# A selective scan over 32 batches: which engine multiplies six of sixteen states with C, in place of five

### What does this kernel compute?

```python
def step(h, inp):
    d_t, u_t, b_t, c_t = inp
    dA = jnp.exp(d_t[..., None] * A)
    h = h * dA + (d_t * u_t)[..., None] * b_t[:, None, :]
    y_t = jnp.einsum('bdn,bn->bd', h, c_t)
    return (h, y_t)
```

### What was edited?

Six states in place of five are GpSimd's, in each direction. They stand two or three apart, in place of three. The number of products with B, of scans and of additions stays the same.

```diff
         UN = 2 * NS
         LP = L + 1
-        POOL_N = [n for n in range(NS - 2) if n % 3 == 1]
+        POOL_N = [1, 3, 6, 8, 11, 13]
         NP = len(POOL_N)
         ND = NS - NP
         RING = 4
```

### What did one profiled run look like?

The page is one execution under the profiler, slowest core; times in us unless marked ns, Lnnn a source line. Parts: engine busy times, 40 slices in busy tenths (PEclk is TensorE's granted clock), DMA queues, the critical chain, the costliest instruction groups (busy, mean ns, idle before and its releaser), DMA issues. The chain is left out here.

```text
span 3286.0 us, 43602 instructions
## 1 busy us (share of the span) xinstructions
PE 3043.1 (93%) x10960; PEld 1886.9 (57%) x10960; DVE 2768.2 (84%) x2242; ACT 2229.8 (68%) x5704; POOL 2783.9 (85%) x1264
## 2 busy tenths in 40 slices
PE   6899999999999999999999999999999986799998
PEld 4555555555555555655555555655555543466665
DVE  2999999999999999999999999999999997722222
ACT  4777777877877777777777777777777764022222
POOL 3999999999999999999999999999999994733333
PEclk8998999999999999999999999999999998899999
DMA  5233333333333333333333333333333334011111
GB/s 179 104 119 125 130 129 129 129 129 128 118 125 119 129 129 129 128 129 129 128 115 125 116 121 125 121 128 129 129 129 122 119 119 126 15 52 57 56 54 44
DMA packets 63395, 375.20 MB, mean 114 GB/s; under 512 B 8790, under 2 KB 33936, under 8 KB 46544
## 3 DMA queue, kind: packets, MB, share of 16 engines
q1 hardware_dynamic: 54736, 351.26, 30.7%
q0 software_dynamic: 8512, 22.42, 2.3%
HBM read 342.98 MB, written 30.68 MB: 114 GB/s over the span
## 5 line engine op out<-in xcount | busy, mean ns | idle before, releaser
L525 POOL TENSOR_TENSOR dbu_s<-rows_bc,du 128x1644 f32<-128x1644 f32 x512 | 1727.3, 3388 | 35.5 <-POOL hp L537 26.5
L753 ACT ACTIVATE da_ps<-delta,a_neg 128x274 f32<-128x274 f32 x3072 | 1340.8, 479 | 395.8 <-DVE hc L1078 309.1
L1067 DVE TENSOR_TENSOR_SCAN da_ps<-da_ps,dbu_s 128x825 f32<-128x825 f32 x704 | 1314.3, 1867 | 61.0 <-ACT da_ps L753 60.9
L914 PE MATMUL y_ps<-hc,ident 128*128 128x512 f32 (+1 forms) x2816 | 1167.6, 546 | 62.6 <-DVE hc L1078 62.6
L914 PEld LDWEIGHTS y_ps<-hc,ident 128*128 128x128 f32 x2816 | 536.7, 200 | 559.1 <-issue 418.0
L1078 DVE TENSOR_TENSOR hc<-da_ps,rows_bc 128x822 f32<-128x822 f32 x704 | 714.3, 1015 | 75.0 <-PE y_ps L914 2.8
L1067 DVE TENSOR_TENSOR_SCAN dbu_s<-da_ps,dbu_s 128x825 f32<-128x825 f32 x320 | 597.4, 1867 | 13.8 <-ACT da_ps L753 13.8
L537 POOL TENSOR_TENSOR hp<-dbu_s,rows_bc 128x822 f32<-128x822 f32 x320 | 570.0, 1781 | 35.3 <-DVE dbu_s L1067 35.3
L909 PE MATMUL y_ps<-hp,ident 128*128 128x512 f32 (+1 forms) x1280 | 504.4, 516 | 0.0
L909 PEld LDWEIGHTS y_ps<-hp,ident 128*128 128x128 f32 x1280 | 249.7, 195 | 209.6 <-issue 166.1
L584 POOL DMA_INDIRECT out<-o_s,idx_u x76 | 75.0, 987 | 251.7 <-DVE o_s L1181 247.4
(11 more groups left out here) (145 smaller groups left out, 2930.0 us busy)
## 6 DMA issues: line engine op xcount, KB each, us to landing
rows_bc<-bc_rows SPq DMA_DIRECT2D x128, 2192.0 KB, 9.0
xt<-in_patches SPq DMA_DIRECT2D x32, 591.0 KB, 3.7
h<-h_s SPq DMA_DIRECT2D x32, 222.8 KB
xh<-h SPq DMA_DIRECT2D x32, 222.8 KB
rows_bc<-in_w SPq DMA_DIRECT2D x2, 3072.0 KB, 16.9
rows<-xh SPq DMA_DIRECT2D x32, 148.5 KB
rows<-xh SPq DMA_DIRECT2D x32, 147.0 KB
rows<-xh SPq DMA_DIRECT2D x32, 115.5 KB
```

The lines of the kernel that those rows point to most:

```text
L525: gp.tensor_tensor(dbu_s[:, s:s + 2, :, 1:LP], b_all[k][:, n:n + 2, :].unsqueeze(2).to_broadcast([128, 2, J, L]), du[:, k, :, :].unsqueeze ...
L753: e = act.activation(da_ps[:, u % 2, LP * j + 1:LP * j + LP], delta[:, k, j, :], ACT.Exp, scale=a_neg[:, J * k + j, n:n + 1])
L914: mm = pe.matmul(y_ps[:, a:b], ident[:, :], hc[:, (dve_units(0, u) + 2 * ND * p) % RING, a:b], start=False, stop=last)
L1067: dve.tensor_tensor_scan(o, a, b, 0.0, ALU.mult, ALU.add).then_inc(scan_ok, 1)
```

### What were the times without the change?

| | before |
|---|---|
| median of three runs | 3288.4 us (3287.98 to 3290.31) |
| profiled execution, its own time | 3289.2 us |
| its span in the trace | 3286.0 us |
| TensorE busy | 3043.1 us (93%) |
| VectorE busy | 2768.2 us (84%) |
| GpSimd busy | 2783.9 us (85%) |
| ScalarE busy | 2229.8 us (68%) |

### Faster or slower?

The kernel now needs 1.4% more time.

The changed kernel takes 3334.14 us (3333.46 to 3336.14, four runs) beside 3289.36 us before in the same session: 1.0141 times, 95% interval 1.0125 to 1.0157, or 45 us more. The profiled execution's span is 3332.1 us (3286.0 before).

A forecast was written before the change was run, and what follows sets the result against it. GpSimd was taken to become the bound: 84.9 us a batch with its short pauses, up to 86.8 with all others. Growth of 2.0 us over 32 batches gave 3288 + 64 = 3352 us, range 3322 to 3388 us.

The forecast's parts named there:

- The direction and the mechanism: Scan stage: GpSimd, given two more products with C a batch, becomes the bound; slower by over 0.2% has chance 0.88.
- VectorE's saving: Scan stage, VectorE: two products with C fewer, 1.015 us each, relieve it of 2.0 us a batch.
- One step of the path: Scan stage, VectorE: its saving of 2.0 us a batch turns into waiting for products with B.
- the pauses for ScalarE's delta and for the scans: GpSimd's waits, 14.3 and 7.9 us, together 1.9 us a batch, should mostly go; if all stay, a batch needs 86.8 us.
- its own short pauses: GpSimd: a product with B waits for the product with C just before it; 1.0 us a batch, taken as 1.4.
- The prediction's sum: Scan stage: a batch grows by 1.6 to 3.5 us; 2.0 us taken, over 32 batches 64 us.
- The length of a batch before: Scan stage: 192 products with B, sixteen a batch, make twelve batches of about 83.3 us in 1000 us.
- its need after the change: GpSimd, a batch: 79.9 us busy plus 3.6 us makes 83.5 us; with 1.4 us of short pauses, 84.9 us.
- The way to the other side: GpSimd's pauses hide more slack, VectorE's 2.0 us a batch is kept whole: 3223 us; faster by over 0.2%, chance 0.07.

### Why was the prediction right, and where its size was off?

**The direction and the mechanism were right.** The forecast was that two more products a batch make GpSimd the last to finish, so that VectorE's saving turns into waiting. In the changed kernel GpSimd is busy for 979.36 of 1000 us, with no wait over 0.2 us. The main cause of the 45 us is GpSimd's load. With an idle time of TensorE filled by matmuls that nobody reads (why is said below), moving state 1 of each direction from VectorE to GpSimd, and nothing else, took the time from 3286.6 to 3334.8 us. With the same filler and GpSimd's twelve products with C cut by a third (1.79 to 1.25 us each, 6.4 us a batch), the same order of work took 3213.4 us in place of 3334.8.

**One step of the path was wrong.** The prediction let VectorE wait for GpSimd's products with B. It waits for those for 1.6 us of 1000 alone. It waits at the gating (21.0 us), for which TensorE must first add GpSimd's products with C (TensorE waits 29.8 us for them), and for ScalarE's exponentials (33.6 us; 6.1 us with TensorE's idle time filled).

**GpSimd's waits went, as forecast.** The prediction let the pauses for ScalarE's delta and for the scans (1.9 us a batch) disappear for the most part once GpSimd came last, and kept its own short pauses, at 1.4 us. After the change the first are gone; the second are 16.2 us in 11.7 batches, 1.4 us. Their dependence on odd states was also borne out: with six odd states there were 113 pauses in place of 74 in 1000 us, and the time was 3357.3 us; with six even states there were none, and it was 3316.1 us.

**The size was 64 us, measured 45.** The prediction's sum made a batch 1.6 us longer if all the pauses for delta and for the scans go and 3.5 us longer if none does, and it took 2.0 us, so it let 0.4 us of them stay. That is the mis-sized term: none of them stayed, and a batch grew by 1.6 us, from 84.1 to 85.7. Over 32 batches this is 13 of the 19 us. The rest lies at the ends: after the change the first gating comes 0.9 us earlier than before it, and the last batch, which prepares no other, is 2.3 us shorter, so that only the 30 batches between them grow.

**A second error cancelled.** The length of a batch before was taken as 1000 / 12 = 83.3 us from a count of products that cut off the ends of the stretch; from one gating to the next it is 84.1 us. So the stretch held 11.9 batches, GpSimd's busy time was 80.6 us a batch (958.68 / 11.9) and not 79.9, and its need after the change 80.6 + 3.6 + 1.4 = 85.6 us and not 84.9; measured are 85.7. The batch before and the batch after were both about 0.8 us too short, so their difference hardly suffered. That was luck.

**What was missing is TensorE's clock.** The prediction took the two full engines, VectorE and GpSimd, for the only limits. There is a chain beside them: TensorE waits for ScalarE's copy of z in front of the transposes of unit 24, its granted clock is then at 0.50 (1.2 GHz), its matmuls of delta come late, ScalarE waits for them, and VectorE for ScalarE's exponentials. Before the change the wait is 1.83 us in most batches. Behind it 10 us had clocks of 0.50 and 0.51 in a batch of 84.7 us, whose mean clock is 0.94, and 5 us had 0.66 in a batch of 83.0 us with a mean of 0.98; VectorE and GpSimd were busy equally long in both to within 1 us. With five states at the new places GpSimd was no more loaded than before the change, but the wait was 3.25 us, batches took 84.5, 86.2 or 89.5 us at mean clocks of 0.98, 0.96 and 0.92, and the kernel 3357.5 us. With the idle time filled by unread matmuls it took 3286.6 us, so that loss was the clock's. The Trainium skill, "TensorE: Matmul & The Clock Gate", section "HAM oscillation — how this bites in real kernels", describes a matmul loop in which a DMA wait in every tile brings the clock down every time. The traces agree in part: with GpSimd's products a third shorter the clock was at 0.50 in the 5 us behind the wait of 3.25 us in every batch from the third on, but in the changed kernel a wait of 2.90 us (at 1332 us) was followed by 10 us at 1.00.

**The clock did not set the time of the changed kernel.** There this chain lies just beneath GpSimd's queue. The idle time filled alone gained nothing (3334.8 us beside 3334.1), and shorter products of GpSimd alone gained only 20 us (3314.5). Both together gained 121 us. The two limits stand 0.6 us a batch apart (85.74 and 85.15 us), so shorter products alone gain no more than that, and the clock alone gains nothing. That the limit which the prediction left out came out the lower of the two was luck as well: with five states at the new places it took 86.4 us a batch.

**The way to the other side was real, but shut.** The prediction's strongest counter-case was VectorE's relief kept whole, 3223 us. With GpSimd's products shortened by leaving out a third of each, and the idle time filled, the time was 3213.4 us; five states at the new places take 3286.6 us with the idle time filled, so VectorE's relief is worth about what was said (73 us, forecast 65) where GpSimd is not in its way.

What stays open: why the wait in front of the transposes is longer with the new places. By the code, TensorE has one addition less to do ahead of unit 24 with the new places than with the old ones, and comes there earlier. The lists of six even and six odd states also leave one addition less, and their waits are 3.23 and mostly 2.93 us, beside 1.83 before the change; an addition takes 1.54 us at full clock. That fits, but no kernel was made to try it by itself. Open is also why the clock stays low for longer in one batch than in the next behind the same wait, and what the time before the change would be with the idle time filled: no kernel tried it. If all its batches took the 83.0 us of those with a mean clock of 0.98, in place of 84.1, it would be some 35 us less, an estimate, and the loss by the change that much more.

### What carries over to other kernels?

When two engines are both over 95% busy, as here, moving work between them is paid by the receiver at its own price: 1.79 us on GpSimd for 1.01 us on VectorE. Once the receiver comes last, its waits for the others can go altogether; here none of them was left. If lifting the engine that never waits gives back little, look for a second limit just beneath it, and lift both in one run before dropping the first theory. Take the length of a loop from the same instruction in two far iterations and not from a count in a cut stretch.

### What did the runs show of the hardware?

An idle time of TensorE of 1.83 us (before) or 3.25 us (with GpSimd's products a third shorter), repeated in the batches, was followed by a granted clock of 0.50, at which an addition of 1.54 us takes 3.03 us. How long the clock stayed there differed from batch to batch behind the same wait: with five states at the new places the wait was 3.25 us, and mean clocks of 0.98, 0.96 and 0.92 went with batches of 84.5, 86.2 and 89.5 us. Eight matmuls that nobody reads, 2.87 us a batch, put in that idle time, were worth 101 us in one kernel (3314.5 to 3213.4) and 71 us in another (3357.5 to 3286.6), and nothing where GpSimd set the time.

A product on GpSimd that needs the end of the product just ahead of it on the same engine paused for 0.22 us; putting an independent product between the two, by the choice of even states, took all of these pauses away.
